# Three small partition-moving copies per head group taken from ScalarE and given to VectorE

## What was changed

The function that made the three gathering copies on ScalarE is removed, with its semaphore and its four calls. VectorE makes the same copies itself, between its two reductions, each counted on its own progress semaphore, which now goes up by 9 for each group instead of 5.

```diff
--- before.py
+++ after.py
@@ -821,7 +821,6 @@
                 v_loaded = [sem(f"b_v_loaded{i}") for i in range(2)]
                 kv_done, kv_hi, kv_lo = sem("b_kv_done"), sem("b_kv_hi"), sem("b_kv_lo")
                 begun, topped, row_ready = sem("b_begun"), sem("b_topped"), sem("b_row_ready")
-                gathered = sem("b_gathered")
                 scored, exped, p_lo = sem("b_scored"), sem("b_exped"), sem("b_p_lo")
                 pv, summed, o_read = sem("b_pv"), sem("b_summed"), sem("b_o_read")
                 o_hi, o_lo = sem("b_o_hi"), sem("b_o_lo")
@@ -845,7 +844,7 @@
 
 
                 BLOCK = 3 * KD
-                TOP_STEPS = 5
+                TOP_STEPS = 9
 
 
                 OUT_PARTS = [(0, k) for k in range(KO_EARLY)] + [(1, k) for k in range(4)]
@@ -983,13 +982,6 @@
                                            kv_ps[0:n, k % 2, 0:KW].rearrange("s (g d) -> s g d", g=KV), ACT.Copy,
                                            scale=1.0 / WS).then_inc(kv_hi, 1)
 
-                    def gather(b, g):
-
-                        n = KV * b + g
-                        act.wait_ge(topped, TOP_STEPS * n + 4)
-                        for i in range(1, 4):
-                            act.activation(tops[0:32, i, :], tops[32 * i:32 * i + 32, 0, :], ACT.Copy).then_inc(gathered, 1)
-
                     def exponent(b, i):
                         n = STEPS * b + i
                         g, c = divmod(i, 4)
@@ -1005,10 +997,7 @@
                         wait(act, o_stored[g % 2], 32 * (2 * b + g // 2))
                         act.activation(oo[:, g % 2, 0, :], o32[:, g % 2, :], ACT.Copy).then_inc(o_hi, 1)
 
-                    for k in range(3):
-                        block_high(0, 0, k)
-                    gather(0, 0)
-                    for k in range(3, 5):
+                    for k in range(5):
                         block_high(0, 0, k)
 
                     def wo_load(n):
@@ -1037,10 +1026,6 @@
                                 out_high(b - 1, 3)
                             if g % 2 == 1 and inside(b + 1, B):
                                 block_high(1 - p, b + 1, (1, 4)[g // 2])
-                            if g < KV - 1:
-                                gather(b, g + 1)
-                            elif inside(b + 1, B):
-                                gather(b + 1, 0)
                             if inside(b + 2, B):
                                 for k in SPLITS[g]:
                                     split_piece(p, b + 2, k)
@@ -1084,11 +1069,14 @@
                             dve.tensor_tensor(upper[:, :], s_ps[:, c, 0:G * Q], upper[:, :], ALU.max).then_inc(topped, 1)
                         dve.wait_ge(topped, at + 3)
                         dve.tensor_reduce(tops[:, 0, :], upper[:, :].rearrange("p (b j) -> p b j", j=32), AX.X, ALU.max,
-                                          apply_transpose=True).then_inc(topped, 1)
-                        dve.wait_ge(gathered, 3 * n + 3)
+                                          apply_transpose=True).then_inc(topped, 2)
+                        dve.wait_ge(topped, at + 5)
+                        for i in range(1, 4):
+                            dve.tensor_copy(tops[0:32, i, :], tops[32 * i:32 * i + 32, 0, :]).then_inc(topped, 1)
+                        dve.wait_ge(topped, at + 8)
                         dve.tensor_reduce(neg_top[:, :, 0], tops[0:32, :, :].rearrange("p i b -> p b i"), AX.X, ALU.max,
                                           negate=True).then_inc(topped, 1)
-                        dve.wait_ge(topped, at + 5)
+                        dve.wait_ge(topped, at + 9)
                         dve.transpose(qT[HD:P, p, 0, g * G:(g + 1) * G, :].rearrange("p h q -> p (h q)").rearrange(
                                       "p (b j) -> p b j", j=32), neg_top[:, :, :].to_broadcast([32, G * Q // 32, 32])).then_inc(row_ready, 1)
```

## What the kernel has to compute

```python
def _L0_xattn_ref(latents, context, Wq, Wk, Wv, Wo):
    H, KV, HD = (16, 4, 96)
    G = H // KV
    b, q_len, _ = latents.shape
    hidden = jnp.concatenate([context, latents], axis=1)
    s_len = hidden.shape[1]
    q = (latents @ Wq.T).reshape(b, q_len, H, HD)
    k = (hidden @ Wk.T).reshape(b, s_len, KV, HD)
    v = (hidden @ Wv.T).reshape(b, s_len, KV, HD)
...
    scores = jnp.einsum('bkgqd,bksd->bkgqs', q, k) * scale
    attn = jax.nn.softmax(scores.astype(jnp.float32), axis=-1).astype(q.dtype)
    out = jnp.einsum('bkgqs,bksd->bkgqd', attn, v)
...
x = x + jnp.tanh(g_xattn[0]) * _L0_xattn_ref(_layernorm(x, axis=-1), ctx_4096, L0_xattn_Wq, L0_xattn_Wk, L0_xattn_Wv, L0_xattn_Wo)
```

## The kernel as it stood

| | before |
|---|---|
| median of 3 runs | 1940.2 us (1940.18 to 1942.89) |
| profiled execution, its own time | 1940.2 us |
| its span | 1938.4 us |
| mean granted TensorE clock | 0.997 |
| PE busy | 1894.5 us, 98% |
| DVE busy | 1130.3 us, 58% |
| ACT busy | 781.1 us, 40% |
| POOL busy | 740.2 us, 38% |

### One profiled run, no edit

How to read it: one execution, slowest core, us unless ns; L and a number is a source line. 1 busy time by engine, 2 the same in 40 slices (tenths; PEclk the granted TensorE clock), 3 DMA queues, 4 the chain that set the end, 5 groups by cost and what they waited for, 6 DMA issues and landing times.

```text
span 1938.4 us, 36560 instructions
## 1 busy us (share of the span) xinstructions
PE 1894.5 (98%) x13646; PEld 1233.8 (64%) x13646; DVE 1130.3 (58%) x2268; ACT 781.1 (40%) x1720; POOL 740.2 (38%) x719
## 2 busy tenths in 40 slices
PE   8999999999999999999999889999999999999998
PEld 3488888885555555555555436666757576666665
DVE  5655546535776777777677754343434455555654
ACT  5421111223666666666666541111111234444441
POOL 0000000212666666666666540010110246767662
PEclk9999999999999999999999999999999999999999
DMA  7435444533222332222234344343433595656661
GB/s 243 143 104 149 122 138 124 142 108 87 69 72 68 88 106 70 71 67 71 67 87 129 81 133 127 99 120 92 119 103 108 168 290 174 210 189 201 216 205 51
DMA packets 342045, 242.83 MB, mean 125 GB/s; under 512 B 272718, under 2 KB 309582, under 8 KB 337452
## 3 DMA queue, kind: packets, MB, share of 16 engines
q1 hardware_dynamic: 314812, 228.70, 41.3%
q10 hardware_dynamic: 27120, 12.60, 2.4%
HBM read 177.01 MB, written 57.94 MB: 121 GB/s over the span
## 4 chain that ended last, share of the span: by engine, by line
PE 82%; ACT 3%; DVE 3%; DMA 2%; issue 1%; POOL 1%; SPq 1%; DVEq 0%; ACTq 0%
PE a_pr L751 12%; PE c_x_ps L1632 9%; PE b_kv_ps L1159 9%; PE d_f_ps L2074 9%; PE b_kv_ps L1163 9%; PE b_o_ps L1205 8%; PE c_t_ps L1653 7%; PE d_a_ps L1859 3%; PE b_s_ps L1178 3%; PE c_f_ps L1686 2%; PE d_s_ps L1827 2%; PE b_s_ps L1191 2%; PE b_s_ps L1189 2%; PE a_pr L747 2%; POOL b_probT L942 1%
## 5 line engine op out<-in xcount | busy, mean ns | idle before, releaser
L942 POOL TENSOR_TENSOR b_probT<-b_exp,b_probT 128x448 f16<-128x448 f32 (+2 forms) x256 | 277.3, 1089 | 234.4 <-ACT b_probT L1001 230.4
L503 POOL TENSOR_TENSOR cT<-ctx_raw,cT 128x375 f16<-128x375 f32 x256 | 220.1, 893 | 143.1 <-ACT cT L498 142.1
L751 PE MATMUL a_pr<-a_yT,proj_q_p 128*128 128x256 f16 x2016 | 221.4, 273 | 0.7 <-DVE a_val L717 0.7
L1163 PE MATMUL b_kv_ps<-wkv_p,cT 128*128 128x384 f16 (+1 forms) x1152 | 216.8, 325 | 0.0
L1159 PE MATMUL b_kv_ps<-cT,wkv_p 128*128 128x375 f16 x1152 | 213.0, 322 | 0.0
L751 PEld LDWEIGHTS a_pr<-a_yT,proj_q_p 128*128 128x128 f16 x2016 | 197.2, 98 | 24.5 <-DVE a_val L717 0.9
L1205 PE MATMUL b_o_ps<-b_probT,b_v 128*128 128x448 f16 (+5 forms) x768 | 188.4, 353 | 9.8 <-POOL b_probT L942 9.8
L999 ACT ACTIVATE b_exp<-b_s_ps 128x448 f32<-128x448 f32 (+2 forms) x256 | 139.3, 544 | 101.8 <-PE b_s_ps L1191 72.3
L2074 PE MATMUL d_f_ps<-wo_early,d_y3T 128*112 128x512 f16 x768 | 175.2, 382 | 0.0
L1163 PEld LDWEIGHTS b_kv_ps<-wkv_p,cT 128*128 128x128 f16 (+1 forms) x1152 | 126.3, 110 | 73.8
L1159 PEld LDWEIGHTS b_kv_ps<-cT,wkv_p 128*128 128x128 f16 x1152 | 112.2, 97 | 82.4
(11 more groups left out here) (215 smaller groups left out, 3102.9 us busy)
## 6 DMA issues: line engine op xcount, KB each, us to landing
ctx_raw<-in_ctx_t SPq DMA_DIRECT2D x32, 1500.0 KB, 7.6
d_cn_raw<-in_ctx_nat SPq DMA_DIRECT2D x32, 512.0 KB
b_qT<-qk_scratch SPq DMA_DIRECT2D x32, 336.0 KB, 4.4
o_scratch<-b_o SPq DMA_DIRECT2D x128, 84.0 KB, 1.9
qk_scratch<-a_heads SPq DMA_DIRECT2D x70, 144.0 KB, 2.1
d_cn_raw<-in_ctx_nat SPq DMA_DIRECT2D x16, 476.0 KB
x_scratch<-c_x SPq DMA_DIRECT2D x14, 512.5 KB, 3.3
tiles_in<-in_x SPq DMA_DIRECT2D x14, 512.0 KB, 4.8
```

The costliest lines, as they stand in the source:

```text
L503: pool.tensor_tensor(cT[:, p, 1, k, 0:S], ctx_raw[:, k, :], cT[:, p, 0, k, 0:S], ALU.subtract).then_inc(split_lo, 1)
L751: last = mm(pr[:, n % PR, 0:GT * P], w[:, b, k, at * P:(at + 1) * P], yT[:, g % 2, a, k, :], start=(x == 0 and k == 0), stop=(x == 2 and k ...
L942: pool.tensor_tensor(pT[0:m, c, 1, :], ex[0:m, i % 2, :], pT[0:m, c, 0, :], ALU.subtract).then_inc(p_lo, 1)
L1163: last = mm(kv_ps[0:n, k % 2, 0:KW], cT[:, p, u, d, a:a + n], wkv_p[:, w, d, KW:2 * KW], start=(r == 0), stop=(r == BLOCK - 1))
```

## Timing with the edit

Change in run time: +1.1%.

The changed kernel took 1960.85 us (median of 4 runs, 1959.39 to 1967.89) against 1940.19 us before: a ratio of 1.011, 95% interval 1.0085 to 1.0137. It is slower by about 20.7 us.

The account below looks back on a forecast made before the run. The prediction took TensorE to bound the stage, with a sum of 0 over 64 groups on its path and under 1 us possible from the first and last batches. It forecast 1940.0 us, no measurable change, range 1937.0 to 1943.0.

Parts of the forecast that it names:

- TensorE bounds the stage: In the stage where the change acts, TensorE sets the time: busy 99.66 of 100 us at the full clock.
- A copy costs about what the nearest small instruction costs: On VectorE, sized by a 32x14 reciprocal, three taking 0.75 us; the row of maxima moves within perhaps 0.2 us.
- ScalarE comes free 1.7 us sooner: After the context pieces ScalarE waits for a TensorE projection block anyway, 1.49 us; the exponentials start where they did.
- The row of maxima, which TensorE's last score matmul needs: Ready at 832.96, while the matmul needing it loaded weights at 834.58: a slack of 1.6 us.
- The way to the other side: Copies of 0.5 us each, or delayed GpSimd residues, start each of 64 groups 0.1 us later: 1947 us; slower by over 0.2%: 0.08.
- The first and last batches: Less projection work hides the chain there; 8 groups might give 0.1 us each, under 1 us together.

## Afterwards

### Why the prediction was wrong

The prediction said 1940.0 us, no change; the kernel took 1960.85 us, 1.1% more (interval 0.85% to 1.37%).

**The main cause.** VectorE's new copies (three a group, 32x14 fp16) are held up while GpSimd runs context splits (the low parts of the fp16 pieces of context, 0.87 us each, up to three in a row), and it is the change itself that lets the splits run there. A copy took 164 ns undisturbed, 594 ns on average and 2650 ns at most. Two runs show it from both sides: with the copies written as one-element maxima, all else the same, none of them took over 160 ns and the kernel took 1941.32 us; with the copies as they are but ScalarE, and so GpSimd's splits, held until they are done, none took over 272 ns and the kernel took 1939.16 us. The kernel before took 1941.83 us on that chip.

- *TensorE bounds the stage, at 99.66 us busy of 100.* Right for 53 of the 64 groups; in the last 11 the chain that makes the maxima counts too (last point of this list). That is why VectorE's lateness cost nothing within the slack and cost time beyond it.
- *A copy costs about what the nearest small instruction costs, 0.25 us, so the row of maxima comes within 0.2 us of where it came.* This is the step that failed. Undisturbed a copy is even cheaper, three in 0.57 us. But the row it was sized by was a reciprocal, of the same shape and another kind of instruction. Three copies took 1.84 to 3.04 us beside three splits, 2.04 beside two, 0.58 beside none in the middle of the stage, 1.78 on average. The cost depended on the form of the instruction and on the neighbour, neither of which the shape shows.
- *ScalarE comes free 1.7 us sooner, but spends that waiting, so nothing changes.* True of ScalarE and of TensorE's waits for it, false as a whole. The prediction followed ScalarE's own next wait and not what its earlier work releases. Its part of the splits, ahead of that wait, started earlier; GpSimd follows each with its low part (it stood idle 41.2 us in 550 us for them before, 0.0 after), and that put 0.87 us instructions on top of the copies. With the copies left out altogether the kernel took 1935.98 us, so the earlier splits alone do no harm.
- *The row of maxima, which TensorE's last score matmul needs, has 1.6 us of slack.* About right, and exceeded: three copies that take 2.76 us instead of an idle 0.75 are 2.0 us late, and the matmul that needs that row, at 759.31 us, waited 0.39 us for it. The slack of the row wasn't the only one: work behind it on VectorE slipped too, and TensorE also waited for key low parts and scaled outputs (8.5 and 7.0 us of weight-load waits in 550 us), which the prediction didn't bound.
- *The way to the other side: copies of 0.5 us each or a delay of GpSimd, 0.1 us a group, 1947 us.* The condition came true (0.59 us) but was priced at a third: 19.5 us over the 64 groups of the stage is 0.3 us a group. And the delay ran the other way: GpSimd's splits took 872 ns against 875 before, and VectorE was held up. The chance of slower, 0.08, was far too low for a change that puts a new kind of instruction on an engine with a busy neighbour.
- *The first and last batches might give under 1 us together, as less work hides the chain there.* Right for the last ones, and only with copies that don't wait: written as one-element maxima they made the last 11 groups 0.9 us shorter (123.4 us against 124.3). Without any copies those groups took 118.4 us. Up to the 53rd group neither differs from the kernel before (556.6 us). With the waiting copies the two parts took 573.5 and 126.9 us.

The rule of the Trainium skill that bears on this (SBUF — State Buffer, Who interferes with whom) is that such a copy on VectorE and an instruction of GpSimd exclude each other, and that the one that comes first holds the other off for the whole of its instruction. The trace agrees that the copy is held off and the reduction is not: at 755.56 us three copies ended 0.23 us after the last of three splits, and the reductions took 154 to 160 ns beside the same splits. It differs on who goes first: by the recorded starts one copy of 2.65 us (at 699.58 us) began 0.12 us ahead of the first of three splits and was held through all of them.

Open is why a copy lets two or three splits pass at one group end and only one at another: of two first copies that both started 0.12 us ahead of the splits, one took 0.18 us (744.54) and the other 2.65 us (699.58). That the two engines contend for ports in SBUF is what the Trainium skill says (same section); the runs show the exclusion and that it hangs on the form of the instruction, not the ports.

### What to carry to other kernels

When work moves to VectorE while GpSimd is busy, size it by the form of the instruction and by what GpSimd runs at that moment, not by a row of the same shape; such a copy within SBUF can be written as a maximum over one element, which here brought 594 ns down to 156. When an engine is freed, follow what its earlier work releases on the third engine: an accidental wait may have been what kept two others apart, and one wait put back took away the whole loss. Slack is to be read for every product of the engine that gets the work, not for the nearest one, and for every part of a stage: work that was free for 53 groups cost 5.9 us in the last 11.

### What the runs showed of the hardware that was not expected

- The same 32x14 fp16 move took 156 ns as a one-element reduction on VectorE (154 to 160), 168 ns as an undisturbed copy there, 212 ns as an activation on ScalarE.
- A copy on VectorE was held off while GpSimd ran its two-input subtractions: 164 ns undisturbed, 1.75 us through two of them, 2.65 us through three in a row, while GpSimd's own instructions kept their 872 ns.
- With nine small reductions a group, VectorE stopped three times for 6.8 to 7.6 us, some 94.6 us apart, at one line, with no wait in the profile; TensorE idled through it; after the first stop its granted clock was 0.50 for 2.5 us (1.2 GHz) and back at 1.00 after 7.5 us. The cause is open.
